# Seven PSUM banks in one ring for score, max and other tiles of a four-block kernel

## What was changed

- Bank 4 stays. The other seven banks form one ring, `AROUND = (6, 7, 0, 1, 5, 2, 3)`. Every score tile, max tile and other tile takes the next bank in the order of PE's program, and waits for whichever engine read that bank last (`bank_free`). Seven tiles stand between two uses of a bank.
- P tile 3 of the next batch moves from step 0 of group 3 to step 3 of group 2. P tile 4 moves from step 0 of group 0 of its own batch to step 3 of group 3 of the batch before; for a layer's first batch it moves to `start`, behind the first eight max tiles of group 1 (on DVE its `low_part` stands there too).
- The negated maxima are stored so that the two rows of a head lie side by side, and `maxima` issues 2 transfers of two rows in place of 4 of one row.
- The end of an attention stage goes round three banks (5, 6, 7) in place of two.

```diff
-        (0, "A", [("P", (4, None, 2, 3)[g])] if g != 1 else []), (1, "A", [("R", 1)]), ...
+        (0, "A", [("P", 2)] if g == 2 else []), (3, "A", [("P", g + 1)] if g >= 2 else []), (1, "A", [("R", 1)]), ...
...
+    def take(phase, kind, key):
+        table[phase, kind, key] = n[0][ring[0] % len(n[0])]
+        ring[0] += 1
...
+            def tile(g, kt, which):
+                for i in which:
+                    take(phase, "score", (g, kt, i))
+                    if g + 2 < NG or b + 1 < B:
+                        take(phase, "max", (g + 2, kt, i))
...
+            walk(tile, others, lambda g, kt: None)
+        ring[0], n[0] = 0, (5, 6, 7)
...
-MAX_BANKS = (0, 1, 5)
+AROUND = (6, 7, 0, 1, 5, 2, 3)
+BANK = banks()
...
-                    for row in range(2):
-                        for e in range(2):
-                            at = HALF * e + KMAX + row
-                            sp.dma_start(qs[at:at + 1, G // NG % 2, 2 * g:2 * g + 2, :].bitcast(F32),
-                                         nmT[HG * row + 2 * e:HG * row + 2 * e + 2, :].bitcast(F32)).then_inc(S[f"nm_ld{g % 2}"], 16)
+                    for e in range(2):
+                        at = HALF * e + KMAX
+                        sp.dma_start(qs[at:at + 2, G // NG % 2, 2 * g:2 * g + 2, :].bitcast(F32), nmT[HG * e:HG * e + HG, :].bitcast(F32)).then_inc(S[f"nm_ld{g % 2}"], 16)
...
-                        if u >= 3 or not isinstance(G, int) or G > 0:
-                            pe.wait_ge(S["mx_done"], G * NU + (u - min(v, 2)))
+                        n = bank_free("max", (g, qt, i), "mx_done", G * NU + (NU * g + qt * HG + i + 1))
...
-                        pe.wait_ge(S["exp_done"], G * NU + (NU * g + kt * HG + i + 1))
+                        n = bank_free("score", (g, kt, i), "exp_done", G * NU + (NU * g + kt * HG + i + 3))
                         at = HALF * (h % 2)
-                        ins = mm(bank(2 + i % 2), ks[at:at + KROW, b % 2, h // 2, kt * P:(kt + 1) * P], qs[at:at + KROW, b % 2, h // 2, :],
+                        ins = mm(bank(n), ks[at:at + KROW, b % 2, h // 2, kt * P:(kt + 1) * P], qs[at:at + KROW, b % 2, h // 2, :],
```

More of the change, by code:

```diff
@@ L80, in other_work @@
     prev, nxt = b > 0, b + 1 < B
-    work = {(kt_, p): list(w) for kt_, p, w in (
-        (0, "A", [("P", (4, None, 2, 3)[g])] if g != 1 else []), (1, "A", [("R", 1)]), (1, "B", [("on", -1)]), (2, "C", [("ot", 0)] if g == 0 else []),
-        (3, "A", [("ot", 1)] if g == 0 else []), (3, "C", [("ot", 2)] if g == 0 else []))}
+    work = {}
+    for kt_, p, w in (
+        (0, "A", [("P", 2)] if g == 2 else []), (3, "A", [("P", g + 1)] if g >= 2 else []), (1, "A", [("R", 1)]), (1, "B", [("on", -1)]), (2, "C", [("ot", 0)] if g == 0 else []),
+        (3, "A", [("ot", 1)] if g == 0 else []), (3, "C", [("ot", 2)] if g == 0 else [])):
+        work.setdefault((kt_, p), []).extend(w)
     own = {
@@ L98, in other_work @@
     for kind, arg in work.get((kt, place), []):
-        if kind == "P" and g and not nxt:
+        if kind == "P" and not nxt:
             continue
@@ L134, in walk @@
             others(g, kt, "C")
[L137 to L146, removed]
-    for l in range(NL):
-        for b in range(B):
[L149 to L156, removed]
-    return table
@@ L160, with banks, others @@
-BANK = banks_of_other_work()
-MAX_BANKS = (0, 1, 5)
+def banks():
+    table, ring, n = {}, [0], [AROUND]
+    def take(phase, kind, key):
+        table[phase, kind, key] = n[0][ring[0] % len(n[0])]
+        ring[0] += 1
+    for l in range(NL):
+        ring[0], n[0] = 0, AROUND
+        phase = ("start", l)
+        for c in range(KC):
+            take(phase, "T1", c)
+        for tile in range(QT - 1):
+            take(phase, "P", tile)
+        for g in range(2):
+            for qt in range(TT):
+                for i in range(HG):
+                    take(phase, "max", (g, qt, i))
+                if (g, qt) == (1, 0):
+                    take(phase, "R", 0)
+                if (g, qt) == (1, 1):
+                    take(phase, "P", QT - 1)
+        for b in range(B):
+            phase = (l, b)
+            def tile(g, kt, which):
[3 more added lines that the diff above has]
+                        take(phase, "max", (g + 2, kt, i))
+            def others(g, kt, place):
+                for kind, arg in other_work(g, kt, place, l, b):
+                    if kind[:2] not in ("LN", "to"):
+                        take(phase, kind, (g + arg) % NG if kind in ("R", "on") else arg)
+            walk(tile, others, lambda g, kt: None)
+        ring[0], n[0] = 0, (5, 6, 7)
+        for key in [("on", NG - 1)] + [("ot", c) for c in range(KC)] + [("pj", t) for t in range(TT)]:
+            take(("end", l), *key)
+        for key in [("T2", c) for c in range(KC)] + [("lg", 0), ("lt", 0)]:
+            table["late", *key] = SPARE
+    return table
@@ L756, in reflect, with max_tiles @@
                     over_partitions(n)
-                def max_tiles(g, qt, which, first):
+                def max_tiles(g, qt, which):
                     if qt == 0 and which[0] == 0:
@@ L852, in start @@
                 def start():
-                    when[0] = "ends"
+                    when[0] = ("start", l)
                     if l == 1:
                         pe.wait_ge(S["evac_done"], TT * B * NE + TT)
+                        pe.wait_ge(S["hh_cp"], RD)
                     if l == 2:
@@ L877, in end @@
                 def end():
-                    when[0] = "ends"
+                    when[0] = ("end", l)
                     value_products(NG - 1, TT - 1)
                     p = 0 if l == 0 else NE + l - 1
+                    for n in range(3):
+                        pe.wait_ge(S[reads[n][0]], reads[n][1])
                     fc1(p, True, B * p, 0)
@@ L1149, in exps @@
                         act.wait_ge(S["pv_done"], G * TT + (TT * g + kt + 15))
-                        A(pT[:, kt % 2 * HG + i, :], bank(2 + i % 2), ACT.Exp, scale=SCALE).then_inc(S["exp_done"], 1)
+                        A(pT[:, kt % 2 * HG + i, :], bank(BANK[when[0], "score", (g, kt, i)]), ACT.Exp, scale=SCALE).then_inc(S["exp_done"], 1)
                 def logits_out(i):
@@ L1529, in tiles @@
                     if g + 2 < NG or nxt:
-                        maxima(g + 2, kt, which, 2 * NU)
+                        maxima(g + 2, kt, which)
                         if kt == TT - 1 and which[-1] == HG - 1:
@@ L1566, in start @@
                         for qt in range(TT):
-                            maxima(g, qt, range(HG), 0)
+                            maxima(g, qt, range(HG))
+                            if (g, qt) == (1, 1):
+                                low_part(it, QT - 1)
                         negate(g)
```

55 lines of the change are left out of this document (29 added, 26 removed).

## The computation

```python
h = modulate(layernorm(x), shift, scale)
q, k, v = split_heads(h @ w_qkv + b_qkv)              # 16 heads of 18 features
attn = softmax(q @ k.T * 18 ** -0.5)                  # per batch and head: 512 x 512
x = x + gate * ((attn @ v) @ w_proj + b_proj)
x = x + gate2 * mlp(modulate(layernorm(x), ...))      # layer 0: 4 experts, the best 2 weighted
x_rot = x + ((x @ U) @ R - x @ U) @ U.T               # between layers 1 and 2; U = qr(P), R = expm
```

## The kernel as it stood

| | us |
|---|---|
| median of three runs | 2026.04 |
| lowest and highest run | 2024.82, 2034.39 |
| profiled execution, its own time | 2024.0 |
| span in that profile | 2022.2 |
| PE, DVE, ACT busy in the span | 1818.6, 1216.9, 951.0 |
| mean granted clock of PE | 0.923 of full speed |

### Profiler output for the unedited kernel

The page is one execution under the profiler, slowest core; times in us unless marked ns, Lnnn a source line. Parts: engine busy times, 40 slices in busy tenths (PEclk is TensorE's granted clock), DMA queues, the critical chain, the costliest instruction groups (busy, mean ns, idle before and its releaser), DMA issues.

```text
span 2022.2 us, 29597 instructions
## 1 busy us (share of the span) xinstructions
PE 1818.6 (90%) x10184; PEld 1186.3 (59%) x10184; DVE 1216.9 (60%) x2635; ACT 951.0 (47%) x1676; POOL 421.2 (21%) x1066
## 2 busy tenths in 40 slices
PE   5798999998999999999688898989987788888998
PEld 4352445445898998998443444448863344434697
DVE  3654777755455464556576777735546677775544
ACT  2144555555444454444145565564431555556543
POOL 0001444555566663444100000000000000000000
PEclk9678989889999999999688999979996889999899
DMA  6335221203011020100222222111003222221100
GB/s 193 108 86 144 83 61 60 63 22 110 1 31 34 1 65 1 64 1 0 87 66 80 68 70 67 53 62 52 1 1 115 73 64 73 65 80 50 49 13 36
DMA packets 69964, 118.95 MB, mean 59 GB/s; under 512 B 8144, under 2 KB 31451, under 8 KB 69780
## 3 DMA queue, kind: packets, MB, share of 16 engines
q1 hardware_dynamic: 65348, 105.00, 16.5%
q0 software_dynamic: 2064, 8.80, 1.8%
q10 hardware_dynamic: 2416, 3.42, 0.5%
HBM read 85.28 MB, written 31.73 MB: 58 GB/s over the span
## 4 chain that ended last, share of the span: by engine, by line
PE 64%; DVE 12%; DMA 9%; SPq 6%; ACT 4%; issue 4%; POOL 0%; DVEq 0%; ACTq 0%
PE ps L913 17%; PE ps L924 16%; DMA qk_rows<-qk 6%; PE ps L794 6%; PE ps L783 6%; DVE mx L1486 5%; PE ps L683 4%; PE ps L734 3%; SPq L386 3%; ACT pT L1150 2%; PE ps L770 2%; PE ps L723 2%; DMA qs<-nmT 1%; PE ps L690 1%; SPq L394 1%
## 5 line engine op out<-in xcount | busy, mean ns | idle before, releaser
L1486 DVE TENSOR_REDUCE mx<-ps 128x1 f32<-128x512 f32 x768 | 485.5, 682 | 131.0 <-PE ps L770 122.5
L1150 ACT ACTIVATE pT<-ps 128x512 f32<-128x512 f32 x768 | 416.2, 593 | 301.9 <-PE ps L783 295.1
L770 PE MATMUL ps<-ks,qs 54*128 54x512 f32 x768 | 337.7, 523 | 72.9 <-DMA ks<-qk_rows 50.6
L783 PE MATMUL ps<-qs,ks 56*128 56x512 f32 x768 | 319.9, 493 | 62.5 <-ACT pT L1150 35.1
L1432 DVE TENSOR_TENSOR gl<-gf,gh 128x512 fp32r<-128x512 f32 x216 | 149.9, 695 | 272.4 <-ACT gh L1073 269.9
L1072 ACT ACTIVATE gf<-ps,cols 128x512 f32<-128x512 f32 x216 | 148.8, 689 | 339.9 <-PE ps L913 339.5
L783 PEld LDWEIGHTS ps<-qs,ks 56*128 56x128 f32 x768 | 129.1, 197 | 273.4 <-ACT pT L1150 142.2
L924 PE MATMUL ps<-w2h,gh 128*128 128x288 f32 x864 | 255.7, 296 | 1.6 <-DVE tmpx L1519 1.3
L924 PE MATMUL ps<-w2h,gl 128*128 128x288 f32 x864 | 254.7, 295 | 0.0
L924 PE MATMUL ps<-w2l,gh 128*128 128x288 f32 x864 | 254.1, 294 | 0.0
L794 PE MATMUL ps<-pT,vaug 128*32 128x512 f32 x1536 | 228.0, 663 | 0.0
(11 more groups left out here) (206 smaller groups left out, 2649.0 us busy)
## 6 DMA issues: line engine op xcount, KB each, us to landing
qk_rows<-qk SPq DMA_DIRECT2D x96, 252.0 KB
qs<-qk_rows SPq DMA_DIRECT2D x96, 144.0 KB
ks<-qk_rows SPq DMA_DIRECT2D x96, 144.0 KB
w1raw<-in_w SPq DMA_DIRECT2D x18, 576.0 KB, 4.1
w2raw<-in_w SPq DMA_DIRECT2D x18, 432.0 KB, 4.9
qs<-qk_rows SPq DMA_DIRECT2D x96, 72.0 KB
ks<-qk_rows SPq DMA_DIRECT2D x96, 72.0 KB
wfc<-in_w_skew POOLq DMA_DIRECT2D x4, 1152.0 KB, 9.6
```

The costliest lines, as they stand in the source:

```text
L770: ins = mm(bank(MAX_BANKS[v % 3]), qs[at:at + KMAX, buf, h // 2, qt * P:(qt + 1) * P], ks[at:at + KMAX, buf, h // 2, :], start=True, stop= ...
L783: ins = mm(bank(2 + i % 2), ks[at:at + KROW, b % 2, h // 2, kt * P:(kt + 1) * P], qs[at:at + KROW, b % 2, h // 2, :], start=True, stop=Tru ...
L1150: A(pT[:, kt % 2 * HG + i, :], bank(2 + i % 2), ACT.Exp, scale=SCALE).then_inc(S["exp_done"], 1)
L1486: V.tensor_reduce(mx[:, g % NG, qt, column(i):column(i) + 1], bank(MAX_BANKS[(NU * g + qt * HG + i - first) % 3]), AX.X, ALU.max).then_inc ...
```

## A guess before measuring

The prediction saw no full engine in the attention windows, but engines waiting for each other, DVE's waits leading. Terms of 37, 12, 21 and 3.5 us sum to 73.5, taking 2024.0 to 1950 us; forecast 1925 to 1975, wider range 1900 to 1998.

## On the chip

Faster: a run takes 3.5% less time than it did.

The median of four runs is 1952.55 us (1948.38 to 1964.5) against 2025.43 of before (four runs, 2018.41 to 2034.39); the ratio is 0.9647, 95% interval 0.959 to 0.9704. The forecast was 1950 us. The profiled execution of after took 1948.4 us, the fastest of its four, with a span 75.6 us under that of the earlier trace rows.

The account below looks back on a forecast made before the run.

Parts of the forecast that it names:

- Term A: Attention steps: ring, early P tile 3 and two fewer transfers shorten DVE's waits for max tiles; 37 us, bounds 15 to 61.7.
- The 0.6: Share taken of the 61.7 us of removable DVE waits for max tiles, giving 37 us.
- swallowed: Rival: DVE and transfers set the pace, steps ending earlier only wait longer for a stack; 1998 us, chance 0.14.
- Term B: Hand-overs of P tiles: DVE waits less for ACT's half; 12 us of 48.9, bounds nothing to 24.
- the quarter: Share taken of DVE's 48.9 us of waits for ACT's half of P tiles, giving 12 us.
- Term C: Closing quarters (groups 2 and 3 of a layer's last batch): ACT becomes the limit; 21 us, bounds 11 to 31.
- Term D: Start of each layer: first maxima leave by 2 transfers, not 4, 1.28 us earlier; 3.5 us in three layers.
- Everything goes: Rival: all of A, half of B, 31 us in C and 3.5 in D go; 1904 us, chance 0.17.
- slower: Rival: ring makes PE stop oftener and shorter, its clock falls; 2067 us with 80 more half-clock steps, chance 0.07.

Follow-up runs that it names:

- the ring alone: Changed kernel with P tiles 3 and 4 back in their old places and maxima in 4 one-row transfers; ratio 0.9858 against the kernel before.
- four transfers: Changed kernel with negated maxima again in 4 one-row transfers, ring and moved P tiles kept; ratio 0.9642 against the kernel before.

## Afterwards

### Why the prediction was right, point by point

- **Term A**, 37 us: DVE's waits for max tiles fell by 34.8. The 0.6 was a choice between bounds, and a mean: of what A counted as removable, layer 0 gave a quarter (4.2 of 18.2 us), layers 1 and 2 gave 0.7 (14.8 of 20.7 and 15.8 of 22.8). The prediction summed the ring and the early P tile 3 in one term, and this was its luck as much as its reading: apart they are far from adding up. Its sentence that the two together, 4.4 us, outrun stalls of up to 2.5 us held, though the ring makes the stalls longer (up to 3.45 us at a border with the ring alone), which it didn't count; the ring without the moves is "swallowed" there.
- **Term B**, 12 us: 16.1. That PE is further ahead fits, but no run changed that alone; the quarter was again a choice, and a little low.
- **Term C**, 21 us: 19.2 (5.5 in layer 0, 7.9 and 5.8). The closing quarters were put at 25 to 28 and 35 us; they take 27.1, 26.9 and 35.0. ACT's idle time there fell from 12.4 and 10.2 to 5.8 and 5.5 us, as meant. That PE's clock would rise with it, from 0.71 and 0.79 to 0.93 and 0.94, was not in the term, so part of the 19.2 us is luck.
- **Term D**, 3.5 us (three times its 1.28 is 3.8): not seen. Outside the windows the two profiles differ by 0.2 us (974.5 and 974.3). From a layer's first P tile to its first score tile the three layers take 127.8 us before and 128.1 after; P tile 4 has moved in there, and may have taken what the transfers gave. The ratio of four transfers is too wide to tell 3.5 us.
- The four add to 70 us. The other 5.3 of the steps are small: DVE's own work is 4.3 us less in the three stretches. The sum came out within 3 us of 1950 by terms that missed to both sides: B and these 5.3 us stood above it, A, C and D below.
- **The rivals.** "Everything goes" didn't: of A's 61.7 us 34.8 went, of B's 24 16.1, of C's 31 19.2. The longest waits, 7.5 and 7.3 us for the stack of group 0, stand as forecast. "Swallowed" is what the ring alone met in the steps. The clock did not fall, as "slower" had it (whose step of the earlier trace rows shows one wait of PE, not two): the mean granted clock is 0.939 against 0.923, and 0.93 and 0.94 in the closing quarters of layers 1 and 2 where the earlier trace rows have 0.71 and 0.79. With two score banks the closing quarters of layer 1 have 0.64. The Trainium skill's page "TensorE: Matmul & The Clock Gate" tells in "A second HAM failure mode: psum-queue depth-cycling" of throughput lost to a clock that goes up and down where PE idles often and briefly between groups. The runs agree that such pauses go with a low clock (0.64 with them, 0.93 without); they don't agree that the cycling itself makes them, since the longer cycle has fewer.

### What to carry to other kernels

Before a tile order is made faster, look for a chain of transfers that starts and ends inside the stretch: here 15.4 us from a tile to its first user spanned a whole group of steps, and nothing inside the group could count until the chain began earlier. Two edits that each seem worth little may be worth the most together, so test a pair as a pair. Here one ring of seven banks over all kinds of tiles beat both fixed shares of the same banks that were tried, but with five banks it was worth next to nothing, and a bank that is released later cost what an earlier start elsewhere gave.

### What was not expected of the hardware

A low clock of PE went with the short waits in the closing quarters and raised their price. The same matmuls and exponentials ran there with a granted clock of 0.64 when a pause of 0.69 us stood between the score tiles of a step, and 0.93 when score tiles came four at a time; the step went from 4.55 to 1.65 us at its best (PE's timeline after, layer 1):

```profile
1294.40 0.73 PE L804 MATMUL ps<-qs,ks 56*128 56x512 f32 x4
...
1296.05 0.73 PE L804 MATMUL ps<-qs,ks 56*128 56x512 f32 x4
```

In the earlier trace rows a closing step with two score banks ran at 1.00 as well as at 0.50, in 3.10 and 4.56 us. So of the 2.9 us between the slowest and the best step about half is the clock and half the banks. What decides between the two clocks is left open here.
